# Twenty-two unread bf16 products on TensorE between the attention phase and the expert phase

**Profile.** How to read it: one execution, slowest core, us unless ns; L and a number is a source line. 1 busy time by engine, 2 the same in 40 slices (tenths; PEclk the granted TensorE clock), 3 DMA queues, 4 the chain that set the end, 5 groups by cost and what they waited for, 6 DMA issues and landing times.

```text
span 689.8 us, 18733 instructions
## 1 busy us (share of the span) xinstructions
PE 617.0 (89%) x6430; PEld 361.3 (52%) x6430; DVE 558.1 (81%) x1724; ACT 482.8 (70%) x1110; POOL 443.7 (64%) x811
## 2 busy tenths in 40 slices
PE   3478899999999999999999999999997199999992
PEld 2345554555555555555555555554444156677782
DVE  7566799999999999899999999999952207776776
ACT  2326668888998988989989899898886144443531
POOL 5513343578888888788888888676676504445546
PEclk9757999999999999999999999999999579999998
DMA  5796989767747767576477476765110113433321
GB/s 116 153 215 163 235 211 242 211 155 177 176 105 225 181 126 214 139 173 169 112 183 182 112 165 182 120 167 117 43 47 15 51 42 93 113 98 96 111 71 41
DMA packets 143959, 95.70 MB, mean 139 GB/s; under 512 B 11884, under 2 KB 139717, under 8 KB 143864
## 3 DMA queue, kind: packets, MB, share of 16 engines
q1 hardware_dynamic: 138728, 85.82, 51.6%
q0 software_dynamic: 4096, 7.81, 3.6%
q10 hardware_dynamic: 1040, 0.87, 0.5%
HBM read 47.70 MB, written 45.74 MB: 135 GB/s over the span
## 4 chain that ended last, share of the span: by engine, by line
PE 64%; ACT 12%; DVE 8%; issue 5%; DMA 4%; POOL 4%; SPq 3%; ACTq 0%; POOLq 0%; DVEq 0%
PE ps_o L613 16%; PE ps_b L586 11%; ACT prob L850 8%; PE ps_a L1517 7%; PE ps_a L568 4%; PE ps_b L1511 4%; DVE mx L1056 3%; PE ps_f L527 3%; PE ps_m L631 2%; PE ps_f L517 2%; PE ps_a L1511 2%; PE ps_f L1511 2%; PE ps_f L522 2%; PE ps_m L659 2%; PE ps_m L644 2%
## 5 line engine op out<-in xcount | busy, mean ns | idle before, releaser
L1056 DVE TENSOR_REDUCE mx<-ps_a 128x2 f32<-128x512 f32 (+1 forms) x576 | 358.0, 654 | 35.3 <-PE ps_a L568 34.4
L850 ACT ACTIVATE prob<-ps_b 128x512 f32<-128x512 f32 (+1 forms) x576 | 302.4, 584 | 48.5 <-PE ps_b L586 46.9
L586 PE MATMUL ps_b<-qs,ks 59*128 59x256 bf16 (+1 forms) x1152 | 184.9, 269 | 10.6 <-ACT prob L850 2.8
L568 PE MATMUL ps_a<-ks,qs 56*128 56x256 bf16 (+1 forms) x1152 | 183.5, 272 | 10.4 <-DMA ks<-stack 6.0
L613 PE MATMUL ps_o<-prob,vp 128*32 128x256 f32 (+1 forms) x2304 | 152.5, 376 | 0.0
L586 PEld LDWEIGHTS ps_b<-qs,ks 59*128 59x128 bf16 x1152 | 78.5, 95 | 100.1 <-ACT prob L850 61.2
L1661 POOL DMA_INDIRECT out<-res,dest x64 | 62.3, 973 | 77.7 <-DVE res L1634 62.3
L1363 POOL DMA_INDIRECT routed<-row,slot x64 | 67.1, 1049 | 33.2 <-issue 29.8
L613 PEld LDWEIGHTS ps_o<-prob,vp 128*32 128x32 f32 x2304 | 57.8, 109 | 52.5 <-issue 31.8
L568 PEld LDWEIGHTS ps_a<-ks,qs 56*128 56x128 bf16 x1152 | 74.7, 95 | 19.1 <-DVE mx L1056 8.1
L1567 ACT ACTIVATE prob<-ps_b,b_sb 128x512 f32<-128x512 f32 x32 | 22.0, 687 | 55.7 <-PE ps_b L1511 54.3
(11 more groups left out here) (156 smaller groups left out, 1007.9 us busy)
## 6 DMA issues: line engine op xcount, KB each, us to landing
stack<-part SPq DMA_DIRECT2D x36, 384.0 KB, 3.6
qs<-stack SPq DMA_DIRECT2D x72, 192.0 KB
ks<-stack SPq DMA_DIRECT2D x72, 192.0 KB
stack<-part SPq DMA_DIRECT2D x36, 256.0 KB, 3.9
stack<-part SPq DMA_DIRECT2D x36, 128.0 KB, 4.6
routed<-empty SPq DMA_DIRECT2D x8, 520.0 KB, 4.8
rows_sb<-routed SPq DMA_DIRECT2D x16, 260.0 KB, 3.6
xt<-x SPq DMA_DIRECT2D x16, 256.0 KB, 2.9
```

Source lines behind the costliest of these rows:

```text
L568: ins = nc.tensor.matmul(ps_a[:, n % 3, qt * S:qt * S + keys.stop - keys.start], qs[half, b, hp, qt * P:(qt + 1) * P], ks[half, b, hp, key ...
L586: ins = nc.tensor.matmul(ps_b[:, 1 - e, kt * n:(kt + 1) * n], ks[half, u % STACKS, hp, kt * P:(kt + 1) * P], qs[half, u % STACKS, hp, quer ...
L850: nc.scalar.activation(prob[:, hp, half * n:(half + 1) * n], ps_b[:, half, 0:n], ACT.Exp).then_inc(exp_done, 1)
L1056: nc.vector.reduce_max(mx[:, u % 2, :, col], ps_a[:, n % 3].rearrange("p (t k) -> p t k", t=2)[:, :, 0:k], axis=AX).then_inc(max_done, 1)
```

**Timings so far.**

| | before |
|---|---|
| median of 3 runs (range) | 690.89 us (690.19 to 691.78) |
| the profiled execution: its time, its span | 691.63 us, 689.8 us |
| mean granted TensorE clock, share of 2.4 GHz | 0.948 |
| TensorE busy | 617.0 us (89%) |
| VectorE, ScalarE, GpSimd busy | 558.1, 482.8, 443.7 us |
| TensorE busy from 528 to 533 us, from 540 to 545 us | 2.56 us, 1.27 us |
| TensorE busy from 545 to 550 us, from 555 to 560 us | 0.00 us, 5.00 us |
| the slices from 534.6 to 551.8 us, TensorE busy | 1x, GpSimd busy | 558.1, 482.8, 443.7 us |

**Reference program.**

```python
x = _layernorm(x + local_attention(x) + global_attention(x))      # x: 32 x 256 x 128, f32, 16 heads
tokens = x.reshape(-1, H)                                         # T = 8192 rows of H = 128
gates = softmax(tokens @ Wg)                                      # E = 8 experts
idx = argmax(gates, axis=1)
mask1 = one_hot(idx, E)
locations1 = cumsum(mask1, axis=0) - 1.0                          # place in the expert's queue
mask1 = mask1 * (locations1 < C)                                  # C = T / E = 1024
gates1 = sum(gates * mask1, axis=1)
hidden = relu(expert_in @ W1 + b1)                                # per expert, F = 512
expert_out = hidden @ W2 + b2
x = _layernorm(x + combine(gates1, expert_out))
```

**Modification.** Behind the last waits of the attention phase and ahead of the expert phase, TensorE gets three groups of products, of 5, 10 and 7. Each multiplies the bf16 identity with 512 columns of `ks` and writes the bank `ps_m`; nothing reads it. The first group waits for the last counts' copy, the second for the last slot, the third for the last scatter's landing.

```diff
         pe.wait_ge(oT_ready, U)
         pe.wait_ge(v_placed, NPAIR)
+
+        def unread_products(n):
+            for _ in range(n):
+                nc.tensor.matmul(ps_m[:], c["ident_bf"][:], ks[:, 0, 0:2].rearrange("p g n -> p (g n)"), start=True, stop=True)
+
+        pe.wait_ge(counts_copied, B)
+        unread_products(5)
+        pe.wait_ge(slot_ready, B)
+        unread_products(10)
+        last = (B - 1) % 3
+        pe.wait_ge(scattered[last], 32 * len(range(last, B, 3)))
+        unread_products(7)
         tail.tensor(pe)
```

**After the run.** Change in run time: -0.53%.

The kernel takes 687.0 us with the change (685.19 to 688.09) against 691.05 us before (690.02 to 691.78): a ratio of 0.9947, 95% interval 0.9928 to 0.9965. A second measurement beside other runs of the kernel before gave 688.88 against 690.23 us, a ratio of 0.9974 (0.9955 to 0.9994). Both are faster, by 4.05 and 1.35 us of the medians. (In the table of the profile before, the last row is a slip: "1x" means nothing there, and the busy times in it are those of the row on VectorE, ScalarE and GpSimd. From 534.6 to 551.8 us TensorE was busy for 2.79 us and GpSimd for 9.22 us.)

A forecast was written before the change was run, and what follows sets the result against it. The last batch's chain of counting, slots, scatter and read-back was taken as the bound, hardly touching TensorE. A held clock saves 3.5 us (687.4 us); mixed with falls, about 2.3 us: 688.6 us, 8 in 10 between 687.0 and 690.6 us.

The forecast's parts named there:

- The sum for a clock that is up: Start of the expert phase: 1.1 us saved in two transpose groups, about 2.4 us in matmuls, together 3.5 us.
- The cost of an unread product: Each added product of 512 columns on TensorE takes 0.21 us at full clock, 0.43 us at half clock.
- The path: Last seven products delay transposes 0.2 us at most; TensorE is busy from 554 to 676 us, so gains reach the end.
- the mixture: Between about 548 and 554 us the clock falls again in some executions, winning 0.5 to 2 us; about 2.3 us overall.
- the fall at about 533 us: Kernel before: TensorE's clock fell from 2.4 to 1.2 GHz after a microsecond with 0.32 us busy, returning at about 560 us.
- The forecast of the other side: Products never raise the clock before rows land; seven cold ones push transposes back: 691.2 us; chance 0.04 slower by over 0.2%.

**Why the prediction was right, and what it had wrong.**

**The main cause.** The expert phase now starts with TensorE at 2.4 instead of 1.2 GHz, because the products keep the engine busy while the last rows travel. Its first four matmul instructions take 1.72 us instead of 3.41 us. With as many products and the same waits, but 8 columns in each product instead of 512, the granted clock stayed at 0.50 until 6.5 us into the expert phase, the first four matmuls took 3.41 us as before, and no change of the time was measured: a ratio of 1.0005 (0.9985 to 1.0025), against 0.9947 (0.9928 to 0.9965) and 0.9974 (0.9955 to 0.9994) in two measurements of the change. So the waits and the added instructions by themselves win nothing that could be measured.

**The sum for a clock that is up held.** It said 3.5 us: 1.1 us in two groups of transposes, 2.4 us in the matmuls up to the old rise. In the profiles of the two kernels, the stretch from the last counts' copy to the second chunk's first matmuls went from 18.44 to 14.92 us, 3.52 us less: 0.17 us ahead of the transposes, 0.89 us in the transposes (1.10 and 1.09 us became 0.67 and 0.63), 2.45 us in the first chunk's matmuls (5.89 became 3.44). The saving in the transposes was put a little high, since they don't halve. How much is won also depends on when the clock would have risen without the products: against the kernel with products of 8 columns, where it took 17.96 us, the stretch is only 3.04 us shorter.

**The cost of an unread product held.** Estimated were 0.43 us cold (at 1.2 GHz) and 0.21 us warm (at 2.4 GHz). Where seven products ran cold, the transposes behind them started 2.94 us after the first: 0.42 us each. Warm, twelve took 2.76 us and seven 1.69 us, so that one more costs 0.214 us. The Trainium skill ("TensorE: Matmul & The Clock Gate", section "Wait — 56ns, not 53.3ns?") gives 426.7 ns cold and 215.7 ns warm from one product of 512 columns to the next. The trace agrees with both.

**The path held.** The forecast was that the last seven products hardly delay the transposes, and that time won there reaches the end. In the changed kernel the transposes waited for the rows and not for the last seven: these ended at about 549.3 us and the transposes began at 550.34 us. From the second chunk's matmuls to the end the changed kernel takes 127.47 us, as the other variants do (127.34 to 127.81 us) and no longer than the kernel before (128.58 us), so the gain reaches the end.

**The step that the runs did not bear out** is the mixture: that between the first fifteen products and the matmuls the engine would be too idle, the clock would fall again in part of the executions, and only about 2.3 us would be won on average. The idleness came as forecast: gaps of 1.58 us ahead of the last seven products and 1.06 us behind them, and between 546 and 552 us TensorE was busy for 2.58 us of 6. But the granted clock stayed at 1.00 through all of it, and in a second execution through gaps of 1.64 and 1.20 us; there the stretch from the last counts' copy was 3.41 us shorter than in the kernel before. The forecast had gone by the fall at about 533 us, behind a microsecond with 0.32 us busy; in that place the three microseconds before had been sparse too (0.27, 0.63 and 0.34 us busy), while the gaps here follow and precede products without a break. A fall was seen where the last seven are left out: with TensorE idle for 4.66 us, the clock fell just when the transposes ran, the first four matmuls took 3.41 us, and the ratio was 0.9996 (0.9974 to 1.0017). The Trainium skill (same page, section "What's actually happening") says: "the default state is throttled, and activity releases the throttle." The trace agrees, in both directions: up to 1.00 at 544.0 us inside the products, back to 0.50 behind the 4.66 us of idleness.

The forecast of 688.6 us lies between the two medians, 687.0 and 688.88 us, and that is in part luck. The first lies on the lower bound of the forecast range, with a gain of 4.05 us, more than the full 3.5 us; the second gain is 1.35 us, less than the 2.3 us of the mixture. Whether the lower one is due to a clock that does fall now and then, the times can't tell, since programs that are the same up to there scatter more: the last counts' copy, ahead of everything that was changed, came between 540.91 and 545.49 us in seven profiled executions.

**The forecast of the other side** was that the products never raise the clock before the rows land and the last seven, cold, delay the transposes. It was not seen with all the products in any run. The nearest was the kernel with only the last seven products: they ran cold for 3.15 us, on the chain, but raised the clock at about 555.7 us, and the time was still below that of the kernel before, at a ratio of 0.9976 (0.9960 to 0.9993).

**What stays open.** The first fifteen products alone showed no gain and the last seven alone won a part. That the fifteen add to the seven is seen in the traces (14.92 and 15.03 us against 15.57 us from the last counts' copy to the second chunk's matmuls) and in the time that an execution spends at half clock, by its mean granted clock (on average 63.9 us with all products, 72.8 us with the seven alone, 71.5 us with the fifteen alone, about 75 us before), but the intervals of the times overlap. In how many executions the clock falls again is not known.

**What to carry to other kernels.**

Where TensorE stands idle on a chain of small steps and DMAs ahead of a dense phase, read the granted clock of the phase's first microseconds: most of the gain to be had is the difference between the first chunk's matmuls and the same matmuls at the full clock (here 5.89 against 3.44 us). Unread products can win it if they last until shortly before the data lands (here 1.06 us before the transposes); raising the clock early and then idling for 4.66 us won nothing that could be measured. Judge a gain of half a per cent by the stretch where the change acts, cut out of several traces, and not by the span of one pair of executions: here the spans differed by 6.5 us and the stretch accounts for 3.52 us.

**What the runs showed of the hardware that was not expected.**

In the changed kernel the granted clock outlived more idleness than the fall at about 533 us in the kernel before had suggested: it stayed at 1.00 over a microsecond with no product at all and the next one with 0.41 us busy (546 to 548 us), where that fall had come behind four microseconds with 0.27, 0.63, 0.34 and 0.32 us busy.

Executions of the same instructions up to the last counts' copy differ by up to 4.6 us there, more than the change wins; the clock in the first 80 us varies as well (0.76 and 0.65 of full speed between 40 and 80 us in two of the profiled executions).
